# Embedding sums on ScalarE, by accumulating copies, in place of VectorE reductions

### Which function is being tuned?

```python
e = jnp.stack([tbl_0[ids[:, 0]], ..., tbl_31[ids[:, 31]]], axis=1)   # 1024 x 32 x 64
z = jnp.sum(e, axis=-1)                                              # the embedding sums, 1024 x 32
outer = jnp.einsum('bpd,pde,bpe->bp', e[:, II, :], kernels, e[:, JJ, :])   # 496 pairs (i < j)
h = jnp.concatenate([z, outer, dense_ctx], axis=1)
h = jnp.maximum(h @ W_top1 + b_top1, 0.0)
h = jnp.maximum(h @ W_top2 + b_top2, 0.0)
y = h @ W_top3
```

### What was edited?

VectorE's one reduction for each pair (two chunks, two embeddings, 64 elements each) is removed. ScalarE, after it has copied the transposed pair, makes four copies of 64 elements each from `x_nat` into a new tile `x_junk` that nothing reads, and each copy also gives the sum of its elements into `x_sums`. ScalarE now signals that the sums of a pair are done.

```diff
+        x_junk = sb("x_junk", [PART, 2, CHUNKS, 2, D])
@@ ScalarE, what == "pair"
                     act.wait_ge(s_xt, n + 1)
                     nc.scalar.copy(x2_of(b)[:, m, :], xt_ps[:, 0:W]).then_inc(s_x2, 1)
+                    slot = n % X_SLOTS
+                    act.wait_ge(s_gather[slot], GATHERED * (n // X_SLOTS + 1))
+                    if b > 1:
+                        act.wait_ge(s_xsumt, b - 1)
+                    if n > 1:
+                        act.wait_ge(s_xsum, n - 1)
+                    for c in range(CHUNKS):
+                        for r in range(2):
+                            last = nc.scalar.activation(x_junk[:, n % 2, c, r, :], x_nat[:, slot, c, D * r:D * r + D], COPY,
+                                                        accum_out=x_sums[:, b % 2, c, 2 * m + r:2 * m + r + 1])
+                    last.then_inc(s_xsum, 1)
@@ VectorE
-                if what == "pair":
-                    b, m = pair_m(s)
-                    slot = s % X_SLOTS
-                    if b > 1:
-                        dve.wait_ge(s_xsumt, b - 1)
-                    dve.wait_ge(s_gather[slot], GATHERED * (s // X_SLOTS + 1))
-                    nc.vector.tensor_reduce(x_sums[:, b % 2, :, 2 * m:2 * m + 2],
-                                            x_nat[:, slot, :, :].rearrange("p c (f d) -> p c f d", d=D),
-                                            mybir.AxisListType.X, ALU.add).then_inc(s_xsum, 1)
```

More of the change, by code:

```diff
@@ L95, in build @@
     ALU = mybir.AluOpType
-    RELU = mybir.ActivationFunctionType.Relu
+    RELU, COPY = mybir.ActivationFunctionType.Relu, mybir.ActivationFunctionType.Copy
     T_SLOTS = 3
```

### Where does the old version spend its time?

One profiled execution on the slowest core, in us unless ns is written; L12 is line 12 of the kernel. 1 busy time (PEld: TensorE's weight loads), 2 busy tenths in 40 slices (PEclk: granted clock), 3 DMA queues, 4 the chain that ended last, 5 costly groups with the idle time before them and its releaser, 6 DMA issues.

```text
span 481.6 us, 8127 instructions
## 1 busy us (share of the span) xinstructions
PE 443.8 (92%) x3328; PEld 255.2 (53%) x3328; DVE 321.8 (67%) x332; ACT 46.6 (10%) x104; POOL 242.5 (50%) x261
## 2 busy tenths in 40 slices
PE   0178999899999989999999999998999999999997
PEld 0045565556665556565656555664556556543432
DVE  1038688787888768787768878787868877841011
ACT  1010101100111011001110010011100000000101
POOL 4777777777777777777777777770000000000000
PEclk9999999999999999999999999999999999999999
DMA  8971111111111111111111111110000000000000
GB/s 324 386 227 26 29 27 27 29 29 26 27 28 27 29 25 30 29 26 29 27 27 29 27 27 29 25 29 4 1 1 0 1 1 1 2 0 0 1 0 0
DMA packets 11622, 19.42 MB, mean 40 GB/s; under 512 B 4897, under 2 KB 5025, under 8 KB 11458
## 3 DMA queue, kind: packets, MB, share of 16 engines
q0 software_dynamic: 8192, 8.40, 7.6%
q1 hardware_dynamic: 3250, 10.36, 5.9%
q10 hardware_dynamic: 144, 0.13, 0.1%
HBM read 18.88 MB, written 0.00 MB: 39 GB/s over the span
## 4 chain that ended last, share of the span: by engine, by line
PE 91%; POOL 3%; DMA 2%; issue 2%; DVE 1%; ACT 0%; DVEq 0%; ACTq 0%
PE t_ps L432 49%; PE z_ps L450 24%; PE xt_ps L412 5%; PE t_ps L493 4%; PE t_ps L434 3%; POOL x_nat L299 3%; PE t_ps L506 3%; PE xt_ps L493 2%; DMA x_nat<-in_tbl,ids_all 1%; DMA ids_all<-in_ids 1%; PE z_ps L493 1%; DVE prod L386 1%; PE t_ps L486 0%; PE t_ps L517 0%; PE xt_ps L486 0%
## 5 line engine op out<-in xcount | busy, mean ns | idle before, releaser
L386 DVE TENSOR_TENSOR prod<-t_ps,x 128x1024 f32<-128x1024 f32 x240 | 278.5, 1215 | 73.8 <-PE t_ps L434 73.8
L299 POOL DMA_INDIRECT x_nat<-in_tbl,ids_all x256 | 242.0, 945 | 81.3 <-issue 74.7
L432 PE MATMUL t_ps<-x,k_sb 64*128 64x256 f32 x1024 | 255.9, 391 | 3.3 <-ACT x L324 1.9
L434 PE MATMUL t_ps<-x,k_sb 64*128 64x256 f32 x960 | 242.4, 393 | 0.0
L432 PEld LDWEIGHTS t_ps<-x,k_sb 64*128 64x128 f32 x1024 | 181.2, 188 | 62.6 <-issue 44.1
L434 PEld LDWEIGHTS t_ps<-x,k_sb 64*128 64x128 f32 x960 | 169.4, 188 | 0.0
L450 PE MATMUL z_ps<-prod,select 128*32 128x512 f32 x1024 | 118.2, 596 | 0.0
L450 PEld LDWEIGHTS z_ps<-prod,select 128*32 128x32 f32 x1024 | 29.2, 109 | 66.4 <-issue 47.5
L412 PE MATMUL xt_ps<-ident,x_nat 128*128 128x128 f32 x128 | 29.0, 310 | 25.3 <-DMA x_nat<-in_tbl,ids_all 25.3
L324 ACT COPY x<-xt_ps 128x256 f32<-128x256 f32 x64 | 23.9, 373 | 261.5 <-PE xt_ps L412 261.5
L412 PEld LDWEIGHTS xt_ps<-ident,x_nat 128*128 128x128 f32 x128 | 13.2, 145 | 57.8 <-issue 44.9
(11 more groups left out here) (32 smaller groups left out, 41.8 us busy)
## 6 DMA issues: line engine op xcount, KB each, us to landing
k_sb<-in_kmat SPq DMA_DIRECT2D x16, 512.0 KB, 10.7
x_nat<-in_tbl,ids_all POOLq DMA_INDIRECT x256, 2.4
w_sb<-in_w SPq DMA_DIRECT2D x1, 1024.0 KB, 14.6
w_sb<-in_w SPq DMA_DIRECT2D x1, 512.0 KB, 13.6
w_sb<-in_w SPq DMA_DIRECT2D x2, 128.0 KB, 13.7
ids_all<-in_ids ACTq DMA_DIRECT2D x1, 128.0 KB, 4.1
z_sb<-in_dense_t SPq DMA_DIRECT2D x2, 64.0 KB, 13.3
b_sb<-in_b SPq DMA_DIRECT2D x1, 2.0 KB, 16.7
```

What stands on the lines that cost most here:

```text
L299: nc.gpsimd.indirect_dma_start(x_nat[:, slot, c, D * r:D * r + D], None, tables[f], bass.IndirectOffsetOnAxis(ap=ids_all[:, at:at + 1], ax ...
L386: last = nc.vector.tensor_tensor(dst[:, :, at:at + n, :], src[:, :, at:at + n, :], xj, ALU.mult)
L432: nc.tensor.matmul(t_ps[:, s % T_SLOTS, j * W:j * W + W], k_sb[0:D, at], x2_of(b)[0:D, a, :], start=True, stop=True)
L434: last = nc.tensor.matmul(t_ps[:, s % T_SLOTS, HB + j * W:HB + j * W + W], k_sb[D:PART, at], second, start=True, stop=True)
```

### How long did it take before?

| | |
|---|---|
| time, median of 3 runs | 483.48 us (483.01 to 483.6) |
| the profiled execution's own time | 483.43 us |
| its span | 481.6 us |
| TensorE matmul (PE) busy | 443.8 us, 92% |
| VectorE (DVE) busy | 321.8 us, 67% |
| ScalarE (ACT) busy | 46.6 us, 10% |
| GpSimd (POOL) busy | 242.5 us, 50% |
| granted TensorE clock | 1.00 (2.4 GHz) in the whole span |
| chain that ended last | PE 91%, POOL 3%, DMA 2%, issue 2%, DVE 1% |

### What was predicted before the run?

TensorE was taken to bound the kernel. Freeing VectorE counted as no gain, and the four block-end stops were to grow from 4.9 to 8.3 us, 3.4 us more, giving 486.9 us, range 484.6 to 489.2.

### What happened to the run time?

The edit hardly moved the run time (-0.29%).

| | time, median | ratio to before (95% interval) | span of the profiled execution |
|---|---|---|---|
| before | 483.55 us (20 runs) | | 481.6 us |
| after | 482.38 us (20 runs) | 0.9971 (0.996 to 0.9982) | 480.4 us |

The kernel became 1.2 us faster, where 3.4 us slower was forecast. Six of the 20 runs of before took 485.45 to 485.8 us, a slower state that no run of after shows; without them its median is 483.39 us and the gain 1.0 us. The granted clock is 1.00 (2.4 GHz) in both traces.

The account below looks back on a forecast made before the run.

Parts of the forecast that it names:

- the price of the sums at the block ends: At the four block ends, TensorE's stops were to cost 8.3 us against 4.9, 3.4 us more; 0.9 us at least.
- Freeing VectorE gains nothing: Taking 64 reductions, 26.1 us, off VectorE frees an engine mostly early, which loses 73.8 us waiting for TensorE's products.
- No gain was counted in the steady state: Away from the block ends, removing VectorE's 64 reductions was counted as worth nothing.
- TensorE's stops at the four block ends: TensorE waits for the last pair's sums: 4.9 us before; after, each stop is ScalarE's 0.6 us copy plus four accumulating copies.
- An accumulating copy costs 0.37 us: On ScalarE, 64 columns cost 0.21 us, plus a sum-writing step with the same fixed part, about 160 ns: 0.37 us, estimated.
- its lower bound: An accumulating copy of 64 columns on ScalarE takes 0.21 us, making the block ends 0.9 us dearer in all.
- The strongest way to a faster kernel: Accumulating copies cost 0.21 us and sum rounds just behind a product start earlier, worth about 2 us: 482.3 us; faster, chance 0.07.

### Why was the prediction wrong?

The main cause of the measured outcome: VectorE's reductions were on TensorE's path after all, in six places out of 64, worth 0.29 us each, 1.74 us, and the new price at the block ends was only 0.9 us. With only those six sums moved to ScalarE the kernel before went from 483.33 to 482.04 us; with six neighbouring sums moved instead it stayed at 483.33 us; with all the reductions put back on VectorE beside ScalarE's sums it was 484.46 us. Of the 4.5 us between the forecast, 486.9 us, and the 482.38 us measured, about 2.5 us is the price of the sums at the block ends (3.4 us forecast, 0.9 us measured) and 1.7 us the gain that was counted as nothing.

1. *Freeing VectorE gains nothing, since it loses 73.8 us waiting for TensorE.* This step failed. That wait is a total over the span. In a run of units without sum rounds between them TensorE makes a unit in 0.86 us (four steps of about 0.215 us) and VectorE multiplies one in 1.215 us, about 1.13 us from one start to the next, so VectorE falls behind until the three slots of `t_ps` are full. A reduction of 0.41 us just ahead of the product that frees the next slot then holds TensorE back: in the trace of before the reduction at 191.59 us pushed the product to 191.92, and the next unit's first matmul came at 193.28 us, 0.44 us after the one before it where 0.21 is usual, with 0.07 us more at the next step. After 32 of the other 58 reductions VectorE stood idle, 1.82 to 1.83 us after each of the six neighbours; there a reduction costs nothing. Behind the other 26 a product followed at once too, but the unit that takes the slot freed by it was not held: at 20 of them it opened 2.7 us or more after that product, and at six in step, 0.19 to 0.20 us after it, where a held one opens after 0.15 us.

2. *No gain was counted in the steady state, on the strength of a list of waits that names no unit waiting for VectorE.* The waits were there as "issue", without a releaser, among the 127 before the weight loads of the units, 44.1 us. That they are waits for a slot of `t_ps` is inferred from their times: 45 unit openings come 0.10 to 0.15 us after the end of the product that freed their slot, and 39 in the kernel after. The kernel after has 115 waits, 40.5 us; the one with six sums moved 121; the one with the reductions put back 127 again.

3. *TensorE's stops at the four block ends are on the path, and grow from 4.9 us.* Right in the mechanism: after, all four end with the accumulating copies, 5.8 us in all. With the last pair's sums made before its copy the stops fell to 2.3 us and the kernel took 478.95 us, 3.4 us less than with the copy first (482.38 us).

4. *An accumulating copy costs 0.37 us, 8.3 us of stops.* The term was too large: the stops took 5.8 us. The sum is indeed written by an instruction of its own, as the estimate assumed, but it overlaps both neighbours: one copy with its read follows the next after 0.24 us, though the two are busy for 248 and 191 ns, and the first starts before ScalarE's copy of the pair has ended. A stop grew by about 0.85 us over the 0.6 us of one that the copy alone ends, 0.21 us for each accumulating copy, the figure that the prediction called its lower bound. At that price the stops give +0.9 us, as measured. The Trainium skill's page "ScalarE: Activation LUTs", section "What ACT_TABLE_LOAD costs", gives an ACTIVATE without pointer operands 186 ns and 0.833 ns for each element, and says that back-to-back ones overlap by about 93 ns; for 64 elements that is 239 ns, an estimate by its figures, and the trace agrees, with 248 ns and an overlap of 0.10 us between ScalarE's copy of the pair and the first accumulating copy.

5. *The strongest way to a faster kernel, 482.3 us: sums at 0.21 us each, and sum rounds that start earlier, worth about 2 us.* Its price was right, but its time came out by luck: no step of 0.06 us or more lies at a sum round; the gain sits at the openings of units that wait for a slot of `t_ps`, worth 1.74 us.

### What carries over to other kernels?

An engine's idle total does not say that its work is free: where a consumer is slower than its producer in a burst, the few instructions that delay the freeing of a buffer for which the producer is already waiting are on the path, here six of 64, and the others are not. Moving these six gave TensorE 1.75 us, moving all 64 gave it 1.74 us. Set the bottleneck engine's instructions of two traces side by side and look at the steps; a wait without a releaser ahead of a buffer's first write may be the wait for that buffer. Before putting a work on another engine, look at where its result is awaited: here the same four instructions in the other order were worth 3.4 us, three times the whole change.

### What did the runs show of the hardware?

An activation with an accumulated output appears as two instructions on ScalarE, ACTIVATE (248 ns for 64 elements) and ACTIVATION_READ_ACCUMULATOR (191 ns), which overlap each other and the next pair, so that 256 of them show 62.1 + 48.8 us busy and take about 256 x 0.24 = 61 us: ScalarE's whole busy time rose from 46.6 to 108.1 us. A TensorE unit held back for its slot lost not only the wait, 0.22 us, but another 0.07 us at its second step, the same at all six places.
